# Axial attention on one core: attend and sums moved ahead of the shift, two projections moved behind it

**Trace summary.** One profiled execution on the slowest core, in us unless ns is written; L12 is line 12 of the kernel. 1 busy time (PEld: TensorE's weight loads), 2 busy tenths in 40 slices (PEclk: granted clock), 3 DMA queues, 4 the chain that ended last, 5 costly groups with the idle time before them and its releaser, 6 DMA issues.

```text
span 305.5 us, 10734 instructions
## 1 busy us (share of the span) xinstructions
PE 271.6 (89%) x4194; PEld 220.7 (72%) x4194; DVE 240.1 (79%) x543; ACT 193.6 (63%) x288; POOL 197.5 (65%) x180
## 2 busy tenths in 40 slices
PE   2677777699999999999999999999999999999664
PEld 2556565477788878787878787878787878788653
DVE  1498774778778888888888888888888877777884
ACT  0101536675878787878787878787878787875320
POOL 8103384799895969696969697978788676260000
PEclk9997989999999999999999999999999999999999
DMA  5970000006575667576666666675757575757001
GB/s 158 299 187 0 1 2 2 2 19 143 138 174 141 156 156 171 138 165 146 158 151 152 157 145 164 139 170 136 173 129 180 126 185 122 182 133 191 20 19 54
DMA packets 34601, 38.84 MB, mean 127 GB/s; under 512 B 4880, under 2 KB 21904, under 8 KB 34576
## 3 DMA queue, kind: packets, MB, share of 16 engines
q1 hardware_dynamic: 33168, 37.77, 52.0%
q10 hardware_dynamic: 1408, 0.72, 0.8%
HBM read 4.92 MB, written 4.19 MB: 30 GB/s over the span
## 4 chain that ended last, share of the span: by engine, by line
PE 68%; DVE 10%; SPq 5%; ACT 5%; DMA 4%; POOL 4%; issue 3%; DVEq 0%; ACTq 0%
PE work_a L920 14%; PE work_b L920 10%; PE sum_ps L1018 9%; PE score_ps L986 9%; PE sum_ps L1045 8%; PE attn_ps L1033 8%; ACT xt L447 4%; PE score_ps L1004 3%; SPq L281 3%; DMA x_sb<-in_x 3%; SPq L276 3%; PE work_a L907 2%; DVE qk_part L799 2%; POOL qk_part L388 1%; PE sum_ps L995 1%
## 5 line engine op out<-in xcount | busy, mean ns | idle before, releaser
L388 POOL TENSOR_TENSOR qk_part<-qk,qk_part 128x512 f16<-128x512 f32 x56 | 64.0, 1166 | 39.3 <-ACT qk_part L464 39.3
L706 DVE TRANSPOSE_TENSOR_REDUCE row_max<-score_ps 128x32 bf16<-128x1024 f32 x64 | 76.3, 1229 | 4.1 <-PE score_ps L976 2.1
L489 ACT ACTIVATE probs<-score_ps,exp_scale 128x1024 f32<-128x1024 f32 x64 | 67.8, 1112 | 17.2 <-PE score_ps L1004 16.4
L1018 PE MATMUL sum_ps<-probs,sum_cols 128*32 128x128 f32 x992 | 33.5, 276 | 0.0
L1045 PE MATMUL sum_ps<-wo_sb,og 128*128 128x128 f32 x240 | 33.4, 282 | 0.0
L724 DVE STREAM_TRANSPOSE sum_t<-sum_ps 128x128 f32<-128x128 f32 x31 | 9.8, 317 | 29.7 <-PE sum_ps L1018 29.7
L1033 PE MATMUL attn_ps<-probs,v_sb 128*32 128x128 f32 x992 | 32.8, 273 | 0.0
L464 ACT CAST qk_part<-qk 128x512 f16<-128x512 f32 x56 | 32.2, 630 | 0.0
L986 PE MATMUL score_ps<-stack 128*128 128x128 f16 x448 | 30.0, 220 | 0.6 <-DMA stack<-qk_part 0.5
L986 PEld LDWEIGHTS score_ps<-stack 128*128 128x128 f16 x448 | 25.1, 98 | 6.5 <-issue 5.0
L1045 PEld LDWEIGHTS sum_ps<-wo_sb,og 128*128 128x128 f32 x240 | 29.2, 192 | 0.3 <-issue 0.2
(11 more groups left out here) (156 smaller groups left out, 619.3 us busy)
## 6 DMA issues: line engine op xcount, KB each, us to landing
stack<-qk_part SPq DMA_DIRECT2D x224, 128.0 KB, 2.4
out<-y_sb SPq DMA_DIRECT2D x32, 128.0 KB, 1.9
x_sb<-in_x SPq DMA_DIRECT2D x7, 512.0 KB, 8.4
x_sb<-in_x SPq DMA_DIRECT2D x2, 256.0 KB, 6.0
w_sb<-in_L_conv_Wkv ACTq DMA_DIRECT2D x1, 256.0 KB, 7.4
w_sb<-in_L_conv_Wq ACTq DMA_DIRECT2D x1, 128.0 KB, 6.5
w_sb<-in_L_conv_Wg ACTq DMA_DIRECT2D x1, 128.0 KB, 7.0
wo_sb<-in_L_conv_Wo ACTq DMA_DIRECT2D x1, 128.0 KB, 6.9
```

The source lines that it names most:

```text
L388: nc.gpsimd.tensor_tensor(qk_part[:, b, 2 * j + 1, g], qk[:, g, j], qk_part[:, b, 2 * j, g], ALU.subtract).then_inc(qk_lo, 1)
L489: nc.scalar.activation(probs[:, pb, HALVES[half]], score_ps[:, HALVES[half]], ACT.Exp, scale=exp_scale[:, 1:2]).then_inc(probs_sb, 1)
L706: nc.vector.tensor_reduce(row_max[:, quads, 0:SUM_BLOCKS], score_ps[:, quads].rearrange("p r k (c t) -> p r (k c) t", c=SUB), AX.X, ALU.ma ...
L1018: done = nc.tensor.matmul(to[q, :], sum_cols[:, k], probs[:, pb, r, k], start=k == 0, stop=k == HEAD_ROWS - 1)
```

**Starting point.**

| what | value |
|---|---|
| median time, 3 runs | 310.9 us (310.58 to 312.07) |
| profiled execution: its own time, its span | 307.3 us, 305.5 us |
| busy over the span: TensorE (PE), weight loads (PEld), VectorE (DVE) | 271.6 us (89%), 220.7 us (72%), 240.1 us (79%) |
| busy over the span: ScalarE (ACT), GpSimd (POOL) | 193.6 us (63%), 197.5 us (65%) |
| window 159.5 to 175.0 us, one step: PE, DVE, ACT, POOL busy | 15.26, 13.47, 12.11, 12.68 us of 15.5 us |
| the same window: granted clock, DMA share | 1.00, 0.65 |
| chain of work that ended last | PE 68%, DVE 10%, SPq 5%, ACT 5% |

**Task.**

```python
def _axial_attn(x, ln_g, ln_b, Wq, Wkv, Wg, bg, Wo, bo):     # x is the group norm of the input
    xn = layer_norm(x) * ln_g + ln_b
    xf = xn.reshape(b * h, w, d)                             # 64 sequences, 128 tokens, 128 channels
    q, k, v = heads(xf @ Wq) * SCALE, heads(xf @ Wk), heads(xf @ Wv)      # 8 heads of 32
    attn = softmax(einsum('bhid,bhjd->bhij', q, k))
    out = einsum('bhij,bhjd->bhid', attn, v)
    return (out * sigmoid(xf @ Wg + bg)) @ Wo + bo
...
return x + _axial_attn(group_norm(x), ...)
```

**Change tried.** On TensorE, attend and sums of the previous pair stand between the turned maxima and the shift (attend first), and two projections stand behind the shift: q and k of the first head group of step it + 2 in the first half, V of step it + 1 in the second. Gates are projected in the first half where V was. On VectorE the gating, inverting and dividing of a pair go together at the end of a half, half a step earlier. Output projections, residuals and stores run in plain order of pairs. GpSimd cuts the lower xt ahead of the group norm and lowers three of the four q and k parts in one step and one in the next; ScalarE's casts and V copies are reordered to match. Steps 0 and 1 have orders of their own, and three warm-up products are added ahead of the first scores.

```diff
-WARM_UPS = (2, 6, 4)
+WARM_UPS = (2, 6, 4, 3)
...
 # SyncE: step
-                if from_step(it, 2):
-                    store(2 * it - 3, 1)
                 if from_step(it, 1):
                     store(2 * it - 2, 0)
+                    store(2 * it - 1, 1)
...
 # GpSimd: step
                 if from_step(it, 1) and has_next(it):
-                    for j in range(2):
-                        lower_part(it + 1, 1 - b, 1, j)
+                    if is_int(it) and it == 1:
+                        lower_part(2, 0, 1, 0)
+                    lower_part(it + 1, 1 - b, 1, 1)
                 residual(it)
-                if is_int(it) and it == 0:
-                    xt_lower(2, 0)
+                if has_second(it):
+                    xt_lower(it + 2, b)
                 if has_fourth(it):
                     group_norm(it + 4, b)
-                if has_second(it) and from_step(it, 1):
-                    xt_lower(it + 2, b)
                 if has_third(it):
                     layer_norm(it + 3, 1 - b)
                 if has_second(it):
-                    for j in range(2):
-                        lower_part(it + 2, b, 0, j)
+                    for g, j in ((0, 0), (0, 1), (1, 0)):
+                        if from_step(it, 1) or g == 0:
+                            lower_part(it + 2, b, g, j)
...
 # ScalarE: step, from the third on
+                    for half in range(2):
+                        take_v(it, b, half)
+                    if has_next(it):
+                        upper_part(it + 1, 1 - b, 1, 1)
+                    if second:
+                        take_xt(it + 2)
+                    for g in range(HG):
+                        take_gates(it, b, g)
+                    if second:
+                        xt_upper(it + 2, b)
+                    for half in range(2):
+                        softmax_exp(2 * it, 0, half)
                 if second:
+                    for j in range(2):
+                        take_qk(it + 2, 0, j)
+                    if is_int(it) and it == 1:
+                        act.wait_ge(raw_score_ps, 8)
+                    for j in range(2):
+                        upper_part(it + 2, b, 0, j)
+                    for j in range(2):
+                        take_qk(it + 2, 1, j)
+                    upper_part(it + 2, b, 1, 0)
                 for half in range(2):
                     softmax_exp(2 * it + 1, 1, half)
...
 # VectorE: step
+            def gate(it, b, half, pb):
+                gate_attention(it, b, half)
+                invert(2 * it + half)
+                divide_by_sums(2 * it + half, pb)
...
-                invert(2 * it - 2)
                 for n in range(2):
                     find_max(2 * it, n)
-                if from_step(it, 2):
-                    add_residual(it - 2, 1, 1)
+                add_residual(it - 1, 0, 0)
+                if has_second(it) and from_step(it, 2):
+                    cut_xt(it + 2)
...
-                gate_attention(it - 1, 1 - b, 0)
+                combine_max(2 * it)
...
-                combine_max(2 * it)
-                divide_by_sums(2 * it - 2, 0)
-                if has_second(it):
-                    cut_xt(it + 2)
-
-                invert(2 * it - 1)
+                gate(it - 1, 1 - b, 1, 1)
+                if is_int(it) and it == 1:
+                    cut_xt(3)
                 for n in range(2):
                     find_max(2 * it + 1, n)
-                add_residual(it - 1, 0, 0)
-                gate_attention(it - 1, 1 - b, 1)
+                add_residual(it - 1, 1, 1)
                 combine_max(2 * it + 1)
-                divide_by_sums(2 * it - 1, 1)
                 if has_fourth(it):
                     ln_stats_of(it + 4, b)
+                gate(it, b, 0, 0)
...
 # TensorE
             def sum_probs(it, half, pb, to=sums):
...
+                if to is sums:
+                    pe.wait_ge(negmax_sb, pair + 2)
...
             pe.wait_ge(raw_stats, STEPS)
+            warm_up(WARM_UPS[3], score_ps[:, 0, 0:2].rearrange("p k t -> p (k t)"))
...
+            def attend_and_sum(it, b, half, pb):
+                attend(it, b, half, pb)
+                sum_probs(it, half, pb)
...
+            def front(it, b):                       # first half of a step, from step 2 on
+                second = has_second(it)
                 raw_scores(it, b, 0)
-                if from_step(it, 2):
-                    project_out(2 * it - 3, 1)
+                project_out(2 * it - 2, 0)
                 if second:
-                    pe.wait_ge(qk_sb, 4 * it)
+                    pe.wait_ge(v_rdy, 2 * it + 2)
                     transpose_x(it + 2, b)
-                if nxt:
-                    ...
-                    project_v(b, 0, work_b)
-                    ...
-                    project_v(b, 1, work_a)
+                pe.wait_ge(v_rdy, 2 * it + 1)
+                project_gates(b, 0, work_b)
+                ...
+                project_gates(b, 1, work_a)
                 transpose_max(2 * it)
-                for g in range(HG if nxt else 0):
-                    pe.wait_ge(v_rdy, 2 * it + 1 + g)
-                    project_gates(b, g, (work_b, work_a)[g])
+                attend_and_sum(it - 1, 1 - b, 1, 1)
                 shift(2 * it)
-                sum_probs(it - 1, 1, 1)
-                attend(it - 1, 1 - b, 1, 1)
+                if second:
+                    for j in range(2):
+                        pe.wait_ge(gate_sb, 2 * it + 1 + j)
+                        project_qk_part(it + 2, b, 0, j)
...
                 raw_scores(it, b, 1)                # second half
-                project_out(2 * it - 2, 0)
+                project_out(2 * it - 1, 1)
                 if second:
-                    for j in range(2):
-                        pe.wait_ge(gate_sb, 2 * it + 1 + j)
-                        project_qk_part(it + 2, b, 0, j)
...
+                    project_qk(it + 2, b, 1)
                 transpose_max(2 * it + 1)
-                if second:
-                    project_qk(it + 2, b, 1)
...
+                attend_and_sum(it, b, 0, 0)
                 shift(2 * it + 1)
-                sum_probs(it, 0, 0)
-                attend(it, b, 0, 0)
+                if has_next(it):
+                    for half in range(2):
+                        ...
+                        project_v(1 - b, half, (work_b, work_a)[half])
```

More of the change, by code:

```diff
@@ L128, in axial_attention @@
         og = sb("og", [P, 2, HG, PT])
-        last_og = sb("last_og", [P, HG, PT])
         y_sb = sb("y_sb", [P, 2, PAIR, C])
@@ L298, in step @@
                     copy_stacks(it + 1, 1 - b)
-                if from_step(it, 2):
-                    store(2 * it - 3, 1)
                 if from_step(it, 1):
                     store(2 * it - 2, 0)
+                    store(2 * it - 1, 1)
             steps_of(sp, step)
-            for pair in (2 * STEPS - 3, 2 * STEPS - 2, 2 * STEPS - 1):
+            for pair in (2 * STEPS - 2, 2 * STEPS - 1):
                 store(pair, pair % 2)
@@ L525, in first_step, with second_step_front @@
                 take_xt(2)
+                xt_upper(2, 0)
                 for half in range(2):
                     softmax_exp(1, 1, half)
[L528 to L534, removed]
+                for j in range(2):
+                    take_qk(2, 0, j)
+                for j in range(2):
+                    upper_part(2, 0, 0, j)
+            def second_step_front():
+                for j in range(2):
+                    take_qk(2, 1, j)
+                for j in range(2):
+                    upper_part(2, 0, 1, j)
+                for half in range(2):
+                    take_v(1, 1, half)
+                for half in range(2):
+                    softmax_exp(2, 0, half)
+                take_xt(3)
+                for g in range(HG):
+                    take_gates(1, 1, g)
+                xt_upper(3, 1)
             def step(it, b):
@@ L539, in step @@
                 second = has_second(it)
-                if has_next(it):
-                    for j in range(2):
-                        upper_part(it + 1, 1 - b, 1, j)
-                if second:
-                    take_xt(it + 2)
-                if has_next(it):
+                if is_int(it) and it == 1:
+                    second_step_front()
+                else:
                     for half in range(2):
                         take_v(it, b, half)
[L549 to L553, removed]
-                if second:
[L556 to L566, removed]
+                    if has_next(it):
+                        upper_part(it + 1, 1 - b, 1, 1)
+                    if second:
+                        take_xt(it + 2)
+                    for g in range(HG):
+                        take_gates(it, b, g)
[3 more added lines that the diff above has]
+                        softmax_exp(2 * it, 0, half)
+                if second:
+                    for j in range(2):
```

(136 more changed lines are left out.)

**Estimate beforehand.** It took TensorE to bound the repeated steps, 15.26 us busy in a window of 15.5 us. Its terms, +4.7 - 2 - 1.6 + 1, made some 2 us slower: 313.0 us, range 305.5 to 317.5.

**After the run.** The kernel now needs 3.3% more time.

The changed kernel takes 319.95 us (318.00 to 320.63, four runs) against 310.74 us (310.00 to 312.07) for the kernel before: ratio 1.033, interval 1.027 to 1.039, some 9.2 us slower. The forecast was 313.0 us with a range of 305.5 to 317.5. Run again, six times beside new runs of the kernel before, the changed kernel took 318.76 us, ratio 1.029 (1.021 to 1.037). Every ratio here goes by the runs that lie within 1.5% of the fastest of their kernel, so it can differ from the quotient of two medians: beside the first four experiments the kernel before had a median of 310.87 us over 13 runs and of 308.52 us over the nine that count.

A forecast was written before the change was run, and what follows sets the result against it.

The forecast's parts named there:

- the small waits: Repeated step: the waits for row maxima and xt should shrink by about 0.3 us, against 0.7 us of new waits.

The follow-up runs named there:

- the first four experiments: Against the changed kernel: step 1's two gaps filled, 318.00 us; step 1 reordered, 314.87 us; sums put behind the shift, 314.62 us; the last two together, 310.07 us.

**Why the prediction was wrong.**

The main cause of the 9.2 us: TensorE waits for ScalarE's exponentials, or for what ScalarE does behind them, and the new order put them in its way at three places. By the rows, step 1 loses 2.8 us, the repeated step 0.36 us eleven times and the last two steps 3.1 us. With turned xt and gates of step 1 put ahead of its exponentials the kernel took 314.9 us instead of 318.8 to 320.0, with the sums put back behind the shift in every half 314.6, and with both 310.1 us, 0.6% above the kernel before as run beside it. The loss of the last two steps is read from rows alone: no run mended it, and with both edits 2.9 us of it are still there.

- *Two projections behind the shift fill only 1.44 us, so the second half of the raw scores waits 0.35 us for the exponentials, twice a step; net 0.4 us a step over twelve steps, 4.5 to 5 us.* Right in mechanism, and near in size. The two projections took 1.51 and 1.54 us, the waits measured 0.28 and 0.32 us, and the step grew by 0.36 us, from 15.52 to 15.88, which is 4.0 us in the eleven steps between step 2 and step 13. Of the small waits, that for the row maxima went (0.24 us) and that for xt stayed. These eleven steps lost 5.5 to 5.9 us in two traces, because the stacks of q and k parts came late as well, which was not forecast: by 1.1 and 1.5 us in step 3, and by 1.0 us in step 13 of one trace.
- *In step 0 the chain of turned xt comes earlier, and 2 us are won.* This step failed. Step 0 did win: the raw scores of step 1 start at 59.98 instead of 64.29, with 1.6 us of projections moved behind them. From the raw scores of step 0's second half on this is 1.8 us, near the forecast; the other 0.9 us go with a granted clock of 0.50 to 0.54 from 43 to 46 us in the profiled execution of the kernel before. There the changed kernel, with three warm-up products more, has 1.00; whether these hold it was not run. But the forecast stopped at step 0. Step 1 has an order of its own, in which ScalarE takes the next xt behind two exponentials, and TensorE waits 1.59 and 1.37 us for it. From its raw scores to the turning of xt in step 2, in a profiled execution with the clock at 1.00 there, the kernel takes 25.92 us, before 19.03, with 4.1 us of projections more to do: 2.8 us lost. Up to step 2 it lost 0.4 us net where 2 were to be won. With turned xt and gates ahead of the exponentials in step 1 alone, the kernel took 3 to 5 us less, and up to step 2, with the work moved there counted, it was 2.8 us ahead of the kernel before.
- *The last residual no longer waits 1.59 us for a store.* Right, a little less in size. That wait is gone, but the residual still waits for its projection, so 1.0 us is won there (1.20 us from the start of the projection to the residual, before 2.19). With 0.4 us won ahead of it the tail behind the last exponential is 1.4 us shorter.
- *In the last two steps the longer way from maxima to shift costs about 1 us.* Mis-sized: 3.1 us. Behind the first shift of each of these steps no projection is left, and the raw scores wait 1.21 and 0.38 us for the exponentials; the last sums wait 2.21 us for them, before 0.33. Against this the waits for VectorE fell from 1.48 and 0.83 us, twice, to 0.92, twice. The 0.35 us had been worked out for two full projections and was not worked out again where they are absent.
- *Range 305.5 to 317.5 us.* Too low: the start went the other way, the last two steps and the middle cost more, and the errors added up.

In one profiled execution the granted clock fell to 0.50 for 9.5 us behind the waits of step 1, and cost 4.3 us there. That isn't the main cause of the measured difference: another execution of the same kernel had the same waits with the clock at 1.00 and still took 316.9 us, and three dummy products in each gap left the median where it was (319.2 against 318.8 us, run side by side), within a noise of some 2 us.

**What to carry to other kernels.**

When products are moved out from between a producer and the next writer of its buffer, add up what is left there against the reader's time, and do it anew for every place with an order of its own: the first steps, the repeated one, the last ones. A wait that goes at one place is won only if the next step doesn't hold a longer one; follow the moved chain one step further, on the engine that serves both. And take two traces before a fall of the clock in one is made a cause.

**What the runs showed of the hardware.**

The granted clock of one and the same kernel falls at different places in different executions. The changed kernel had 0.50 from 74 to 83.5 us in one, and in another 1.00 there but 0.75 from 306 to 310 us. One fall they share: from 24 to 32 us all eight traces lie below 1.00, these two at 0.79 and 0.57. The kernel before, 13 runs side by side, had spans from 305.0 us at a mean clock of 0.991 to 311.0 us at 0.967, which is more than half of the effect studied here. The Trainium skill, "TensorE: Matmul & The Clock Gate", Part 1, says that the activity gate knows two levels only and that its watch on activity runs free of the kernel's start. The rows agree on the levels, 0.50 and 1.00, with other values only in stretches that hold a change. The second point would let the same wait meet that watch differently in two executions, which no run here shows.
